# Attention stage: side products, statistics and norm moved to other places between the score fills

## The diff under test

The side work gets other places in the order of TensorE, VectorE and ScalarE, and some of it another of the two side banks. On TensorE the side work, which stood behind all three fills of a head, now stands behind a single fill (h, f). The second values product moves from head 11 to head 6; the key product and the first values product go one fill later; the output transposes are parted; the turns of the layer norm and of the residual change order and places in heads 12 to 14. On VectorE the statistics move from heads 8 and 9 to 5 and 6, the norm from 11 and 12 to 8 to 10, and on ScalarE the turned norm's scaling from heads 14 and 15 to 13 and 14. The wait of the output transposes on the last normalisation goes out of the helper and to its callers. Which work is done, and its sizes, stay as they are.

```diff
--- before.py
+++ after.py
@@ -1063,9 +1063,9 @@
             return ps[:, n, :]
 
         MAX0, SIDE_A, MAX2, SIDE_B = 3, 5, 6, 7
-        PV_BANK = (SIDE_A, SIDE_A, SIDE_A, SIDE_B)
-        TOP_BANK = (SIDE_A, SIDE_B, SIDE_A, SIDE_A)
-        O_BANK = SIDE_B
+        PV_BANK = (SIDE_A, SIDE_A, SIDE_B, SIDE_B)
+        TOP_BANK = (SIDE_B, SIDE_B, SIDE_A, SIDE_A)
+        O_BANK = (SIDE_B, SIDE_B, SIDE_A, SIDE_B)
         OUT_BANK, DELTA_BANK = (SIDE_B, SIDE_A), (SIDE_A, SIDE_B)
         HALF_X = NB // 2
 
@@ -1187,11 +1187,10 @@
         def pe_turn_o(pe, b, g):
             pe.wait_ge(*oe(b, g + 1))
             for n in range(TT):
-                last = pe.transpose(bank(O_BANK)[:, n * P:(n + 1) * P], oT[g % 2][:, n * P:(n + 1) * P], ident[:, :])
+                last = pe.transpose(bank(O_BANK[g])[:, n * P:(n + 1) * P], oT[g % 2][:, n * P:(n + 1) * P], ident[:, :])
             last.then_inc(otp.sem, 1)
 
         def pe_turn_tok(pe, b, f):
-            pe.wait_ge(*on(b, NG))
             for n in range(TT):
                 last = pe.transpose(bank((SIDE_A, SIDE_B)[f])[:, n * P:(n + 1) * P], o_tok[:, n, f * P:(f + 1) * P],
                                     ident[:, :])
@@ -1226,7 +1225,6 @@
         def pe_batch(pe, i, first, last, turn):
             for h in range(HEADS):
                 g = h // GROUP
-                after = (i, g + 1) if g + 1 < NG else (i + 1, 0)
                 for f in range(3):
                     if f == 2 and h % GROUP == 0 and not (first and h == 0):
                         pe_pv_bank_free(pe, i, h, first, last)
@@ -1236,73 +1234,79 @@
                         pe_max(pe, i, h + AHEAD, f)
                     elif not last:
                         pe_max(pe, i + 1, h + AHEAD - HEADS, f)
-                    if f == 1 and h % GROUP == 1 and not (last and g == NG - 1):
-                        if h > 1:
-                            pe.wait_ge(*oe(i, g))
-                        else:
-                            pe.wait_ge(*(hTf(i + 1, DK) if first else oe(i - 1, NG)))
-                        pe_turn_max(pe, *after)
-                if h == 0 and not last:
-                    pe.wait_ge(*hTl(i + 1, DK))
-                    if first:
-                        pe.wait_ge(*neg(i, N_SHIFT))
-                    pe_qk(pe, 0)
-                if h == 1 and not last:
-                    pe.wait_ge(*neg(i, 2 * N_SHIFT))
-                    pe_qk(pe, 1)
-                if h in (2, 3) and not last:
-                    pe.wait_ge(*qr(i + 1, h - 1))
-                    pe_qk(pe, h)
-                if h == 5 and not last:
-                    pe.wait_ge(*neg(i, 3 * N_SHIFT))
-                    pe_values(pe, i + 1, (0,))
-                if h == 5 and not first:
-                    pe.wait_ge(*(neg(i, 2 * N_SHIFT) if last else qr(i + 1, 4)))
-                    pe_turn_o(pe, i - 1, 3)
-                if h == 6 and not first:
-                    pe.wait_ge(*(neg(i, 3 * N_SHIFT) if last else ve(i + 1, 1)))
-                    for f in range(DK):
-                        pe_turn_tok(pe, i - 1, f)
-                if h == 8:
-                    pe.wait_ge(*(qr(i + 1, 4) if first else yl(i - 1, 2)))
-                    pe_turn_o(pe, i, 0)
-                if h == 9 and not first:
-                    pe.wait_ge(*on(i, 1))
-                    pe_out(pe, i - 1, 0)
-                if h == 10:
-                    if not first:
-                        pe.wait_ge(*neg(i, 4 * N_SHIFT))
-                        pe_out(pe, i - 1, 1)
-                    pe.wait_ge(*(on(i, 1) if first else dl(i - 1, 1)))
-                    pe_turn_o(pe, i, 1)
-                if h == 11:
-                    if not first:
-                        pe_turn_delta(pe, i - 1, 0)
-                    if not last:
-                        pe.wait_ge(*on(i, 2))
-                        pe_values(pe, i + 1, (1,))
-                if h == 12 and not first:
-                    pe.wait_ge(*(on(i, 2) if last else ve(i + 1, 2)))
-                    pe_turn_delta(pe, i - 1, 1)
-                if h == 13:
-                    pe.wait_ge(*(ve(i + 1, 2) if first else xs(i - 1, 2)))
-                    pe_turn_o(pe, i, 2)
-                    if turn:
-                        pe.wait_ge(*neg(i + 1, N_SHIFT))
-                        pe_turn_ln(pe, i + 2, 1, SIDE_A)
-                if h == 14 and turn:
-                    pe.wait_ge(*hTf(i + 2, 1))
-                    pe_turn_ln(pe, i + 2, 0, SIDE_A)
+                    pe_side(pe, i, h, f, first, last, turn)
+
+        def pe_side(pe, i, h, f, first, last, turn):
+            at = (h, f)
+            if f == 1 and h % GROUP == 1 and not (last and h + GROUP > HEADS):
+                g = h // GROUP
+                if g:
+                    pe.wait_ge(*oe(i, g))
+                else:
+                    pe.wait_ge(*(neg(i, N_SHIFT) if first else oe(i - 1, NG)))
+                pe_turn_max(pe, *((i, g + 1) if g + 1 < NG else (i + 1, 0)))
+            if at == (0, 2) and not last:
+                pe.wait_ge(*hTl(i + 1, DK))
+                pe_qk(pe, 0)
+            if at == (2, 0) and not last:
+                pe.wait_ge(*neg(i, 2 * N_SHIFT))
+                pe_qk(pe, 1)
+            if at in ((2, 2), (3, 2)) and not last:
+                pe.wait_ge(*qr(i + 1, h - 1))
+                pe_qk(pe, h)
+            if at == (5, 2) and not first:
+                pe.wait_ge(*(neg(i, 2 * N_SHIFT) if last else qr(i + 1, 4)))
+                pe_turn_o(pe, i - 1, 3)
+            if at == (6, 0) and not last:
+                pe.wait_ge(*neg(i, 3 * N_SHIFT))
+                pe_values(pe, i + 1, (0,))
+            if at == (6, 2) and not last:
+                pe.wait_ge(*(qr(i + 1, 4) if first else on(i - 1, NG)))
+                pe_values(pe, i + 1, (1,))
+            if at == (7, 0) and not first:
+                pe.wait_ge(*on(i - 1, NG))
+                pe.wait_ge(*(neg(i, 3 * N_SHIFT) if last else ve(i + 1, 1)))
+                pe_turn_tok(pe, i - 1, 0)
+            if at == (7, 2) and not first:
+                if not last:
+                    pe.wait_ge(*ve(i + 1, 2))
+                pe_turn_tok(pe, i - 1, 1)
+            if at == (9, 0):
+                pe.wait_ge(*(ve(i + 1, 2) if first else yl(i - 1, 2)))
+                pe_turn_o(pe, i, 0)
+            if at == (10, 1) and not first:
+                pe.wait_ge(*on(i, 1))
+                pe_out(pe, i - 1, 0)
+            if at == (10, 2) and not first:
+                pe.wait_ge(*neg(i, 4 * N_SHIFT))
+                pe_out(pe, i - 1, 1)
+            if at == (11, 1):
+                pe.wait_ge(*(on(i, 1) if first else dl(i - 1, 1)))
+                pe_turn_o(pe, i, 1)
+            if at == (11, 2) and not first:
+                pe_turn_delta(pe, i - 1, 0)
+            if at == (12, 2) and turn:
+                pe.wait_ge(*(neg(i, 4 * N_SHIFT) if first else xs(i - 1, 1)))
+                pe_turn_ln(pe, i + 2, 1, SIDE_A)
+            if at == (13, 2) and turn:
+                pe.wait_ge(*hTf(i + 2, 1))
+                pe_turn_ln(pe, i + 2, 0, SIDE_A)
+            if at == (14, 0) and not first:
+                pe.wait_ge(*(oe(i, 3) if last else neg(i + 1, N_SHIFT)))
+                pe_turn_delta(pe, i - 1, 1)
+            if at == (14, 2):
+                pe.wait_ge(*(hTf(i + 2, DK) if turn else xs(i - 1, 1)))
+                pe_turn_o(pe, i, 2)
 
         def pe_pv_bank_free(pe, i, h, first, last):
             if h == 0:
                 pe.wait_ge(*on(i - 1, 3))
             elif h == GROUP:
-                pe.wait_ge(*(neg(i, N_SHIFT) if last else qr(i + 1, 3)))
+                pe.wait_ge(*(on(i - 1, 3) if last else qr(i + 1, 3)))
             elif h == 2 * GROUP:
                 pe.wait_ge(*(ve(i + 1, 1) if first else yl(i - 1, 1)))
             else:
-                pe.wait_ge(*(neg(i, 4 * N_SHIFT) if first else xs(i - 1, 1)))
+                pe.wait_ge(*on(i, 2))
 
         @block.tensor
         def _(pe):
@@ -1359,9 +1363,10 @@
             pe_batch(pe, NB - 2, False, False, False)
             pe_batch(pe, NB - 1, False, True, False)
             b = NB - 1
-            pe.wait_ge(*on(b, 3))
+            pe.wait_ge(*xs(b - 1, 2))
             pe_pv(pe, b, NG - 1)
             pe_turn_o(pe, b, NG - 1)
+            pe.wait_ge(*on(b, NG))
             for f in range(DK):
                 pe_turn_tok(pe, b, f)
             for m in range(DK):
@@ -1422,7 +1427,7 @@
 
         def dve_normal(dve, b, g):
 
-            src = bank(O_BANK).rearrange("p (q h c) -> p q h c", q=TT, h=GROUP)
+            src = bank(O_BANK[g]).rearrange("p (q h c) -> p q h c", q=TT, h=GROUP)
             dve.wait_ge(*otp(b, g + 1))
             if g or not (isinstance(b, int) and b == 0):
                 dve.wait_ge(*(on(b, g) if g else on(b - 1, NG)))
@@ -1475,32 +1480,35 @@
                     if f == 1 and h % GROUP == 1 and not (last and h + GROUP > HEADS):
                         g = h // GROUP
```

(95 more changed lines are left out.)

## The computation

```python
h = _layernorm(x, axis=-1) * (1 + ca) + sa
x = x + ga * _L1_attn_ref(h, ...)
...
qkv = (x @ w_qkv).reshape(Bx, Tx, 3, H, HD)
q, k, v = (qkv[0], qkv[1], qkv[2])
scores = jnp.einsum('bhqd,bhkd->bhqk', q, k) * SCALE
scores = jnp.where(causal[None, None], scores, -jnp.inf)
scores = scores + head_scales[None, :, None, None] * geo_bias
attn = jax.nn.softmax(scores, axis=-1)
out = jnp.einsum('bhqk,bhkd->bhqd', attn, v)
return out @ w_out
```

## The kernel as it stood

| what | before |
|---|---|
| time, median of 3 | 2603.57 us (2599.26 to 2610.87) |
| profiled execution's own time | 2596.58 us |
| its span | 2594.7 us |
| TensorE busy | 2247.9 us (87%) |
| VectorE busy | 1617.8 us (62%) |
| ScalarE busy | 1315.2 us (51%) |
| mean granted TensorE clock | 0.947 |

### One profiled run, no edit

The page is one execution under the profiler, slowest core; times in us unless marked ns, Lnnn a source line. Parts: engine busy times, 40 slices in busy tenths (PEclk is TensorE's granted clock), DMA queues, the critical chain, the costliest instruction groups (busy, mean ns, idle before and its releaser), DMA issues. The chain is left out here.

```text
span 2594.7 us, 45213 instructions
## 1 busy us (share of the span) xinstructions
PE 2247.9 (87%) x15010; PEld 1665.2 (64%) x15010; DVE 1617.8 (62%) x3570; ACT 1315.2 (51%) x2260; POOL 436.6 (17%) x364
## 2 busy tenths in 40 slices
PE   7999999999699998488888888888888883279997
PEld 6766666676588886355555655655666573169896
DVE  4667666766444444776666666666666575755654
ACT  3656565565355554645555555555555552034442
POOL 0000000000011112501111111111110031046663
PEclk8999999999799998799999999999999986589998
DMA  3300000000100000132233233333232148046543
GB/s 111 120 0 0 0 0 0 0 0 0 33 0 0 0 0 19 47 87 77 74 82 77 73 81 78 81 85 85 77 75 75 25 161 272 0 144 131 121 92 33
DMA packets 122975, 156.64 MB, mean 60 GB/s; under 512 B 26896, under 2 KB 104096, under 8 KB 122784
## 3 DMA queue, kind: packets, MB, share of 16 engines
q1 hardware_dynamic: 104480, 129.85, 17.9%
q0 software_dynamic: 14336, 25.44, 5.2%
q10 hardware_dynamic: 4096, 0.53, 0.1%
HBM read 96.26 MB, written 58.98 MB: 60 GB/s over the span
## 5 line engine op out<-in xcount | busy, mean ns | idle before, releaser
L1401 DVE TENSOR_REDUCE at_top<-psum 128x1 f32<-128x512 f32 (+3 forms) x1024 | 458.8, 483 | 287.5 <-PE psum L1125 287.3
L1584 ACT ACTIVATE out_x<-psum 128x512 f32<-128x512 f32 (+1 forms) x768 | 386.4, 531 | 356.8 <-PE psum L1143 354.2
L1141 PE MATMUL psum<-out_x 98*128 98x512 bf16 (+3 forms) x1024 | 281.6, 302 | 24.8 <-DMA out_x<-at_neg_top 15.3
L1123 PE MATMUL psum<-out_x 96*128 96x512 bf16 (+3 forms) x1024 | 280.2, 301 | 9.9 <-DMA out_x<-qk_parts 9.3
L1125 PE MATMUL psum<-at_mask_q,at_ident_b 128*128 128x128 bf16 x1024 | 198.6, 220 | 0.0
L1143 PE MATMUL psum<-at_mask_k,at_ident_b 128*128 128x128 bf16 x1024 | 198.5, 220 | 0.0
L1141 PEld LDWEIGHTS psum<-out_x 98*128 98x128 bf16 x1024 | 99.9, 98 | 115.9 <-ACT out_x L1584 35.7
L1155 PE MATMUL psum<-out_x,at_values 128*32 128x512 f32 (+3 forms) x2048 | 151.8, 437 | 11.9 <-ACT out_x L1584 11.0
L1123 PEld LDWEIGHTS psum<-out_x 96*128 96x128 bf16 x1024 | 100.6, 98 | 63.3 <-issue 9.7
L2385 POOL DMA_INDIRECT out<-ex_result,slot_tokens x64 | 119.0, 1859 | 103.1 <-DVE ex_result L2517 88.5
L1155 PEld LDWEIGHTS psum<-out_x,at_values 128*32 128x32 f32 x2048 | 61.0, 110 | 93.8 <-issue 64.5
(11 more groups left out here) (403 smaller groups left out, 5869.3 us busy)
## 6 DMA issues: line engine op xcount, KB each, us to landing
out_x<-qk_parts SPq DMA_DIRECT2D x128, 192.0 KB
out_x<-qk_parts SPq DMA_DIRECT2D x128, 128.0 KB
qk_parts<-at_q_parts SPq DMA_DIRECT2D x96, 128.0 KB
qk_parts<-at_k_parts SPq DMA_DIRECT2D x96, 128.0 KB
x_residual<-in_x SPq DMA_DIRECT2D x16, 512.0 KB, 3.8
out_x<-qk_parts SPq DMA_DIRECT2D x128, 64.0 KB
token_rows<-ro_h_tok SPq DMA_DIRECT2D x16, 512.0 KB, 3.0
token_rows<-ro_gate_row SPq DMA_DIRECT2D x16, 512.0 KB, 4.1
```

The source lines that it names most:

```text
L1123: pe.matmul(out, q_stack[0:STACK, h, qt * P:(qt + 1) * P], k_stack[0:STACK, h, 0:w], start=True, stop=True)
L1141: pe.matmul(bank(bk)[:, col:col + w], k_stack[0:STACK + N_SHIFT, h, kt * P:(kt + 1) * P], q_stack[0:STACK + N_SHIFT, h, kt * P:T], start=T ...
L1401: dve.tensor_reduce(top[:, h, qt:qt + 1], bank(MAX_BANK[f])[:, col:col + w], AX.X, ALU.max).then_inc(mxr.sem, 1)
L1584: act.activation(probs[:, slot(h), 512 * f:512 * f + w], bank(f)[:, 0:w], ACT.Exp).then_inc(ex.sem, 1)
```

## Timing with the edit

Run time went down by 2.9%.

| | before | after |
|---|---|---|
| time, median | 2602.27 us (2599.26 to 2610.87, 4 runs) | 2526.64 us (2525.49 to 2530.71, 4 runs) |
| ratio | 1 | 0.9707 (95% interval 0.9681 to 0.9733) |
| span of the profiled execution | 2594.7 us | 2523.7 us |

The kernel is 76 us (2.9%) faster; the forecast was 2562 us, with a range from 2535 to 2600 us.

A forecast was written before the change was run, and what follows sets the result against it. TensorE was taken as the limit, only its 7.35 us idle a batch able to shrink: 5.25 us gained less 1.9 and 0.7 charged, net 2.65, about 42 us over 16 batches; 2562 us, range 2535 to 2600 (8 in 10).

The forecast's parts named there:

- The feared way to a slower kernel: Attention: denser TensorE work lowers its granted clock to 0.90, 53.5 us become 59.4, ending at 2656 us; slower had 0.09.
- the waits of six pieces: TensorE's idle time in a batch, at pieces one fill or none behind what frees their bank; 5.25 us goes.
- values product: First values product, waiting 1.2 us a batch: gets a fill and a transpose ahead, statistics delay VectorE; 0.7 goes.
- key product: Key product, waiting 0.9 us a batch: one more fill (0.55 us) ahead leaves 0.35, so 0.55 goes.
- output transposes: Attention output transposes, waiting 1.05 us a batch: the second values product and several fills come between; 1.05 goes.
- late row of maxima: Score fills at head 8, waiting 1.15 us a batch: the second values product gives the row time; 0.8 goes.
- weighted sums: Value-weighted sums, waiting 0.8 us a batch: they gain 0.5.
- layer norm transposes: Layer norm transposes, waiting 1.65 us a batch: all 1.65 goes.
- The charge against it: Per batch: 1.9 us for VectorE's lag in heads 13 to 15 and head 0's row, 0.7 for heads 9 and 10.
- new places at heads 9 and 10: Placement of pieces at heads 9 and 10: charged 0.7 us a batch.
- The row for head 0: Row of maxima for head 0: gets 0.9 us less time; counted within the 1.9 us charge.
- The surplus itself: Heads 13 to 15: VectorE has about 9 us of work against TensorE's 6.2, a lag of 2.9 us.

## Afterwards

### Why the forecast had the direction right and the gain too small

**The cause of the 76 us.** TensorE limits the attention stage and has the same work before and after. What went is waiting: counted over eight whole batches, its idle time fell from 7.3 to 3.0 us a batch, and the batch from 60.7 to 55.6 us. Most waits stood at a product placed directly behind the small VectorE or ScalarE piece that frees its PSUM bank; one, at the score fills, was for a DMA that brings the row of maxima. The experiments split the gain: putting two products (the key product and the first values product) one score fill later gave 31 us when added and cost 29 us when undone; moving the second values product from head 11 to head 6, with the output transposes parted behind it, gave 19 us; putting the third value-weighted sums into the other bank, with the residual transposes one fill later, gave 15 us more; the rest, mainly the layer norm transposes and the third output group's with the statistics, gave 10 us. No single step has half of it.

**That the limit is TensorE and the gain its waits: right.** The granted clock stayed at 1.00 (2.4 GHz) from 1300 to 1900 us before and after, with TensorE busy 527.6 and then 567.4 us of 600. The feared way to a slower kernel, a lower clock under denser work (2656 us), did not occur. Its premise was misread: the forecast took the digit 9 of the busy early slices for a clock of 0.9, but a 9 stands for 0.9 and more, and in the kernel before TensorE was busy 549.6 of the 550 us from 100 to 650 us at a granted clock of 1.00:

```profile
100.00:650.00 550.00, 549.61 (x2515) 375.02 (x2513) 375.66 (x614) 321.85 (x500) 13.08 (x13) 1.00 0.02 6
```

At the start of the stage, from 1060 to 1120 us, the granted clock was 0.77 before and 0.69 after, but it was 0.69 too with the statistics and norm moved alone, where TensorE was busy for 527.5 of the 600 us, as before. So the lower value there does not come from the waits that went; what sets it was not tested.

**The waits that go: nearly right.** The forecast took 5.25 us a batch off the waits of six pieces. Their rows lost 5.6 us: values product 1.05 (forecast 0.7), key product 0.56 (0.55), output transposes 1.06 (1.05), late row of maxima 0.43 (0.8), weighted sums 0.78 (0.5), layer norm transposes 1.75 (1.65). That the sum fits better than its terms is in part luck: two terms were too small and one too large by 0.3 to 0.4 us each.

**The charge against it: the step that failed.** The forecast charged 2.6 us a batch for new waits, 1.9 of it for VectorE falling behind in heads 13 to 15 (about 9 us of its work against 6.2 of TensorE's, a lag put at 2.9 us) and for a late row of maxima at head 0, and 0.7 for new places at heads 9 and 10. The rows show 1.2: 0.49 us ahead of a maxima fill in head 0, which is VectorE's lag, 0.41 more ahead of the third output group's transposes, which wait on ScalarE's scaled norm, and 0.33 more ahead of the output product. The row for head 0 caused no wait. The surplus itself was mis-sized. The 9 us fit the sum of durations (19 instructions, 9.04 us), but VectorE's instructions overlap a little: in the batch looked at, it was busy 7.85 of the 8.20 us that it took for heads 13 to 15 in the kernel after, second line below. TensorE took 7.21 us for the same heads, first line: 6.54 busy and 0.67 idle. So VectorE fell back by 1.0 us and not by 2.9. A maxima bank that is refilled a head later takes up part of such a lag; how much was not tested.

```profile
core 0: us, PE busy (x) PEld busy (x) DVE busy (x) ACT busy (x) POOL busy (x), PEclk, DMA share, GB/s
1557.23:1564.44 7.21, 6.54 (x64) 4.89 (x62) 6.34 (x15) 6.40 (x13) 0.00 (x0) 1.00 0.24 49
1557.98:1566.18 8.20, 7.04 (x67) 5.11 (x66) 7.85 (x19) 7.24 (x15) 0.00 (x0) 1.00 0.12 35
```

**What the sum left out.** TensorE's busy time fell by 0.7 us a batch though its work is the same, and the forecast had no term for that. In the traces a 128-column matmul lasts 0.22 us, but the next starts 0.06 us later when nothing holds it; the remaining 0.16 us overlap. From the kernel after:

```profile
1505.58 0.22 PE L1123 MATMUL psum<-out_x 96*128 96x128 bf16 x1
...
1505.64 0.22 PE L1125 MATMUL psum<-at_mask_q,at_ident_b 128*128 128x128 bf16 x1
...
1505.70 0.27 PE L1141 MATMUL psum<-out_x 98*128 98x256 bf16 x1
```

Ahead of a wait they do not, and the profile books them as busy. The waits fell from nine a batch to five and a short one of 0.14 us, which makes 0.5 to 0.6 us by this reckoning, an estimate, of the 0.7. The Trainium skill's page "TensorE: Matmul & The Clock Gate", section "Step-by-step: what each phase is for", says that the drain of one matmul overlaps the fill of the next and that an isolated one cannot hide it; the trace agrees, by the 0.22 and 0.06 us. The Trainium skill's page "Perfetto Trace Analysis", in its opening note, calls matmul busy time a bad metric of how close a kernel is to roofline, because matmuls are pipelined; here it indeed moved by 0.7 us a batch with no work changed. So net 2.65 us was forecast and 5.05 measured: of the difference about 1.4 come from the charge, 0.7 from this and 0.3 to 0.4 from the waits that go. With the charge alone put right the same sum gives 4.0 us a batch, about 60 us over 15 batches; the forecast's range ended at 67 us of gain, so the charge alone does not explain that the time lies below it. The forecast multiplied by 16 batches, where there are 15 steps from batch to batch; that worked the other way, by under 3 us.

**The statistics and norm.** The forecast gave their move no gain of its own and counted it only as a delay of the values product. Right: alone it left the time at a ratio of 1.0007. With everything else changed, putting them back cost 14 us, since the layer norm transposes then wait 0.80 us a batch for the last piece of the norm, and the output product 0.3 us more.

**A releaser misread.** The sums at head 12 waited 0.78 us, and the profile before named ScalarE's exp. Taking the values product from in front of them made it 1.43 us, released by VectorE's addition to the residual, and giving the sums the other bank made it 0. So that addition, the last reader of the bank's former content, held them in that run. Before, the addition ended at 1526.40 us and the exp at 1526.42, and the sums began at 1526.53; which of the two held them is left open.

### What to carry to other kernels

Where several engines pass a few PSUM banks around, list for each product the piece that frees its bank and count how much of the limiting engine's own work stands between; a wait of 1 us goes when about 1 us of work that is needed anyway is put there. Before taking filler work away from in front of a product, look at the second-latest of its releasers: the wait may reappear, and longer, as with the sums here. When summing the gain, take each wait that disappears with its lost overlap. Before charging a lag of another engine, take its busy time from the trace and not the sum of its instructions' durations, and set it against the time that the limiting engine takes for the same stretch, waits included. And compare windows that hold whole batches: here the 0.7 us of busy time would have been 1.0 by windows of fixed length.

### What the runs showed that had not been expected

- Two single fills, about 0.55 us of work each with a transpose group beside one, were worth 31 us over the run, about as much as the larger regrouping of products and banks together (34 us).
- TensorE's busy time is not fixed by its work: 53.4 and 52.7 us a batch for the same products at the same granted clock of 1.00.
- VectorE's 19 instructions of heads 13 to 15 last 9.04 us in sum and keep it busy for 7.9.
- Removing 1.4 us of work from in front of a waiting product lengthened its wait by 0.65 us (0.78 to 1.43).
